# Packing high and low context parts into the half-empty last tile of a two-layer cross-attention kernel

## The edit

The 61 tokens of the last tile stand twice among its 128 rows: rows 0 to 60 and rows 64 to 124. The keys are loaded twice, so that the exponentials come out twice. `eh` holds the high context part in rows 0 to 60 and the low part in rows 64 to 124; `el` holds the high part in rows 0 to 60 and zeros elsewhere. High probabilities by `eh` and low probabilities by `el` then make up the sum of the three products.

```diff
+LOW = 64
+TAIL = P * (NT - 1)
+LOADS = (8, 14)
@@ load_pair
             sp.dma_start(K["kb"][r0:r0 + DH * parts, n, 0:TXT[layer]], src).then_inc(loaded, 16)
+            if layer:
+                src = KS[bass.ds(2 * (k + o // B) + i, 1), o % B, 0:parts, :, TAIL:TXT[1]].rearrange("h j d k -> (h j d) k")
+                sp.dma_start(K["kb"][r0:r0 + DH * parts, n, TAIL + LOW:LOW + TXT[1]], src).then_inc(loaded, 16)
@@ prepare, v_pieces
-                return ((1, [vcut[0:rows, :, c, t, :, 0:DH] for c in range(2)],
+                at = ((0, 0), (LOW, 0), (0, 1)) if t == NT - 1 else ((0, 0), (0, 1))
+                return ((1, [vcut[r0:r0 + rows, :, c, t, :, 0:DH] for r0, c in at],
-                        (2, [vcut[0:rows, :, c, t, :, DH + 1:VW[1]] for c in range(2)], dots))
+                        (2, [vcut[r0:r0 + rows, :, c, t, :, DH + 1:VW[1]] for r0, c in at], dots))
@@ prepare, ScalarE
-                            for t0, t1, rows in ((0, NT - 1, P), (NT - 1, NT, TXT[1] - P * (NT - 1))):
-                                nc.scalar.activation(context_part(K["eh"], rows, b, t0, t1), e32[0:rows, t0:t1, :], ACT.Copy,
+                            for t0, t1, rows in ((0, NT - 1, P), (NT - 1, NT, TXT[1] - TAIL)):
+                                if t0:
+                                    nc.scalar.activation(context_part(K["el"], 0, rows, b, t0, t1), e32[0:rows, t0:t1, :], ACT.Copy,
+                                                         scale=scale[0:rows])
+                                nc.scalar.activation(context_part(K["eh"], 0, rows, b, t0, t1), e32[0:rows, t0:t1, :], ACT.Copy,
                                                      scale=scale[0:rows]).then_inc(eh_done, 1)
...
                             last = nc.scalar.activation(dst[0], src, ACT.Copy, scale=scales[0:rows, which:which + 1].bitcast(F32))
+                            if t == NT - 1:
+                                last = nc.scalar.activation(dst[2], src, ACT.Copy, scale=scales[0:rows, which:which + 1].bitcast(F32))
@@ prepare, GpSimd
+                last = nc.gpsimd.memset(vcut[0:TXT[1] - TAIL, :, 1, NT - 1, :, DH], 1.0)
@@ prepare, VectorE
-                            nc.vector.scalar_tensor_tensor(out=context_part(K["el"], rows, b, t0, t1), in0=e32[0:rows, t0:t1, :],
+                            low = context_part(K["eh"], LOW, rows, b, t0, t1) if t0 else context_part(K["el"], 0, rows, b, t0, t1)
+                            nc.vector.scalar_tensor_tensor(out=low, in0=e32[0:rows, t0:t1, :],
@@ attend, TensorE scores
-                        pe.wait_ge(kq_loaded[n], 128 * uses(k, o + d, RING))
+                        pe.wait_ge(kq_loaded[n], 16 * LOADS[layer] * uses(k, o + d, RING))
@@ attend, TensorE unit
                     pe.matmul(ps, hi, eh, start=(t == 0), stop=False)
-                    pe.matmul(ps, hi, el, start=False, stop=False)
-                    last = pe.matmul(ps, lo, eh, start=False, stop=(t == NT - 1))
+                    if t < NT - 1:
+                        pe.matmul(ps, hi, el, start=False, stop=False)
+                        last = pe.matmul(ps, lo, eh, start=False, stop=False)
+                    else:
+                        last = pe.matmul(ps, lo, el, start=False, stop=True)
@@ attend, VectorE
                         nc.vector.memset(kb[HALF * i:HALF * i + MROWS, :, TXT[0]:NV], 1.0)
+                        nc.vector.memset(kb[HALF * i:HALF * i + MROWS, :, TAIL + LOW:LOW + NV], 1.0)
```

More of the change, by code:

```diff
@@ L336, in copy_transposed, with context_part @@
                 copy(dst, src).then_inc(freed[n], 1)
-            def context_part(part, rows, b, t0, t1):
+            def context_part(part, r0, rows, b, t0, t1):
                 if isinstance(b, int):
-                    return part[0:rows, b, t0:t1, AT:AT + C]
-                return part[0:rows, bass.ds(b, 1), t0:t1, AT:AT + C].rearrange("p b t c -> p (b t) c")
+                    return part[r0:r0 + rows, b, t0:t1, AT:AT + C]
+                return part[r0:r0 + rows, bass.ds(b, 1), t0:t1, AT:AT + C].rearrange("p b t c -> p (b t) c")
             def v_pieces(n, t, rows):
                 dots = banks[n % 8][0:rows, 2 * D:2 * D + IP[1]].unsqueeze(1).unsqueeze(1).to_broadcast([rows, PAIRS, 2, IP[1]])
-                return ((1, [vcut[0:rows, :, c, t, :, 0:DH] for c in range(2)],
+                at = ((0, 0), (LOW, 0), (0, 1)) if t == NT - 1 else ((0, 0), (0, 1))
+                return ((1, [vcut[r0:r0 + rows, :, c, t, :, 0:DH] for r0, c in at],
                          banks[n % 8][0:rows, D:2 * D].rearrange("p (g i d) -> p g i d", g=PAIRS, i=2)),
-                        (2, [vcut[0:rows, :, c, t, :, DH + 1:VW[1]] for c in range(2)], dots))
+                        (2, [vcut[r0:r0 + rows, :, c, t, :, DH + 1:VW[1]] for r0, c in at], dots))
             @block.scalar
@@ L494, in batch @@
                             dve.wait_ge(eh_done, 2 * b + n - 4)
-                            nc.vector.scalar_tensor_tensor(out=context_part(K["el"], rows, b, t0, t1), in0=e32[0:rows, t0:t1, :],
+                            low = context_part(K["eh"], LOW, rows, b, t0, t1) if t0 else context_part(K["el"], 0, rows, b, t0, t1)
+                            nc.vector.scalar_tensor_tensor(out=low, in0=e32[0:rows, t0:t1, :],
                                                            scalar=scales[0:rows, 0:1].bitcast(F32),
-                                                           in1=context_part(K["eh"], rows, b, t0, t1), op0=ALU.mult, op1=ALU.subtract).then_inc(el_done, 1)
+                                                           in1=context_part(K["eh"], 0, rows, b, t0, t1), op0=ALU.mult, op1=ALU.subtract).then_inc(el_done, 1)
                     if first:
```

## The program it belongs to

```python
q = heads(hidden_states @ W_q)                       # B=4, S=256, H=20, Dh=8
k_t = heads(text_ehs @ W_k); v_t = heads(text_ehs @ W_v)   # 1597 tokens
probs_t = softmax(einsum('bhsd,bhtd->bhst', q, k_t) * attn_scale)
text_out = einsum('bhst,bhtd->bhsd', probs_t, v_t)
qsem = l2norm(einsum('bhst,bte->bhse', probs_t, text_ehs))   # e = 256
sem = einsum('bhse,bne->bhsn', qsem, l2norm(ip_ehs))         # 4 ip tokens
probs_ip = softmax(q @ k_ip * attn_scale + 0.5 * sem) * spatial_mask
out = (text_out + probs_ip @ v_ip) @ W_out + b_out + residual
```

## Baseline

| What | Before |
| --- | --- |
| Time, median of 3 runs | 1633.8 us (1633.62 to 1636.08) |
| Profiled execution | 1639.99 us |
| Its span | 1638.2 us |
| TensorE busy | 1484.0 us (91%), 13030 matmuls |
| VectorE busy | 1147.8 us (70%) |
| ScalarE busy | 1067.3 us (65%) |
| Granted TensorE clock, mean | 0.955 |

### Its profile

One profiled execution on the slowest core, in us unless ns is written; L12 is line 12 of the kernel. 1 busy time (PEld: TensorE's weight loads), 2 busy tenths in 40 slices (PEclk: granted clock), 3 DMA queues, 4 the chain that ended last, 5 costly groups with the idle time before them and its releaser, 6 DMA issues. The chain is left out here.

```text
span 1638.2 us, 37041 instructions
## 1 busy us (share of the span) xinstructions
PE 1484.0 (91%) x13030; PEld 923.9 (56%) x13030; DVE 1147.8 (70%) x1677; ACT 1067.3 (65%) x1880; POOL 179.5 (11%) x327
## 2 busy tenths in 40 slices
PE   6799778888888889499999999999999999999995
PEld 4455322222222235177677777767677777767774
DVE  5888777777777743777677676767677776767624
ACT  2455467777777772377677776767676776767742
POOL 4633300000000002000000000000000000000000
PEclk9999879999999997599999999999999999999996
DMA  4267831111111100301100001000111001100000
GB/s 146 95 185 207 201 93 49 47 47 47 47 47 47 49 18 23 96 24 28 28 27 23 19 27 28 27 15 27 28 27 28 15 27 28 27 23 23 6 1 16
DMA packets 72911, 80.46 MB, mean 49 GB/s; under 512 B 21528, under 2 KB 60044, under 8 KB 72796
## 3 DMA queue, kind: packets, MB, share of 16 engines
q1 hardware_dynamic: 72796, 78.72, 17.3%
HBM read 49.92 MB, written 28.75 MB: 48 GB/s over the span
## 5 line engine op out<-in xcount | busy, mean ns | idle before, releaser
L1142 DVE TENSOR_TENSOR pl<-pe,ph 128x1024 f16<-128x1024 f32 (+1 forms) x280 | 319.5, 1141 | 100.9 <-ACT ph L1075 98.6
L1072 ACT ACTIVATE pe<-ps_x 128x1024 f32<-128x1024 f32 x240 | 246.2, 1026 | 136.6 <-PE ps_x L965 131.7
L1127 DVE TENSOR_REDUCE mx<-ps_y 128x2 f32<-128x800 f32 (+2 forms) x240 | 236.2, 984 | 129.8 <-PE ps_y L917 129.6
L1003 PE MATMUL ps_v<-eh,pl 128*128 128x269 f16 x1040 | 292.5, 281 | 3.6 <-issue 3.6
L1001 PE MATMUL ps_v<-eh,ph 128*128 128x269 f16 x1040 | 294.6, 283 | 0.0
L1002 PE MATMUL ps_v<-el,ph 128*128 128x269 f16 x1040 | 293.5, 282 | 0.0
L1001 PE MATMUL ps_n<-eh,ph 128*128 128x269 f16 x1040 | 290.7, 279 | 0.0
L1002 PE MATMUL ps_n<-el,ph 128*128 128x269 f16 x1040 | 290.2, 279 | 0.0
L1003 PE MATMUL ps_n<-eh,pl 128*128 128x269 f16 x1040 | 289.2, 278 | 0.0
L1075 ACT CAST ph<-pe 128x1024 f16<-128x1024 f32 (+1 forms) x280 | 275.6, 984 | 8.9
L1127 DVE TENSOR_REDUCE mx<-ps_x 128x2 f32<-128x800 f32 x160 | 158.6, 991 | 123.7 <-PE ps_x L917 123.5
(11 more groups left out here) (305 smaller groups left out, 1828.0 us busy)
## 6 DMA issues: line engine op xcount, KB each, us to landing
v_cols<-vcut SPq DMA_DIRECT2D x4, 1690.0 KB, 13.6
vb<-v_cols SPq DMA_DIRECT2D x40, 169.0 KB, 2.3
e<-in_ctx SPq DMA_DIRECT2D x4, 1536.0 KB
kb<-k_parts SPq DMA_DIRECT2D x80, 74.9 KB
kb<-k_parts SPq DMA_DIRECT2D x80, 74.7 KB
k_parts<-kp SPq DMA_DIRECT2D x12, 400.0 KB
vb<-v_cols SPq DMA_DIRECT2D x40, 117.0 KB, 2.0
qb<-q_parts SPq DMA_DIRECT2D x160, 25.0 KB
```

Of the source, the lines that this page charges most:

```text
L1003: last = pe.matmul(ps, lo, eh, start=False, stop=(t == NT - 1))
L1072: nc.scalar.activation(dst, src, ACT.Exp, scale=SCALE).then_inc(exp_done, 1)
L1127: nc.vector.tensor_reduce(mx[:, (o + d) % 2, c, :], scores_bank(p)[:, :, 0:w], AX.X, ALU.max).then_inc(chunk_max, 1)
L1142: nc.vector.tensor_tensor(pl[:, o % 2, t0:t1, :], pe32[:, 0, t0:t1, :], ph[:, o % 2, t0:t1, :], ALU.subtract).then_inc(low_done, 1)
```

## Expected

TensorE was taken to set the pace in the second layer's attention. From 1633.8 us, 18.5 of saved products came off and 3.2 of costs went on: 1618.5, taken as 1617.5 us since costs may hide; range 1613.0 to 1622.0.

## Timing with the edit

Run time went down by 1.0%.

Seven runs of either kernel on the same chips gave a median of 1620.16 us after (1613.33 to 1626.97) and 1635.21 us before (1628.82 to 1642.68). The medians differ by 15.1 us. The ratio, which is taken over the same chips, is 0.9895 with a 95% interval from 0.9873 to 0.9917: 17.2 us less, give or take 3.6 us. The forecast was 1617.5 us, with 1613.0 to 1622.0 as the range.

What follows compares the result with a forecast made beforehand.

Steps and rivals of the forecast that it cites:

- The main cause: Second layer's attention, where TensorE sets the pace: 4 x 40 = 160 fewer products take 18.5 us off the path.
- The price of a product: TensorE's product stream in the second layer's attention: each product costs 0.1157 us between starts, not its 280 ns pipeline length.
- TensorE's 5.4 us of idle time put down to issue: Second layer's attention: TensorE busy 293.56 of 300 us, its idle time put down to issue and to no other engine.
- The cuts on ScalarE: Three more ScalarE operations in each of four batches; perhaps half of 4 x 1.3 us shows: 2 us.
- The copied keys: Loads per pair go from 8 to 14: hidden in the steady state, some 1 us later at the layer's start.
- two added memsets: Two small memsets were forecast to cost under 0.3 us.
- VectorE and ScalarE: Second layer's attention: 6.8 us of slack in a pair's 22.8, so they should not set the pace at 22.3.
- The way to slower: Six small loads per pair hold up the key ring, TensorE starts pairs 1 us late: 1658 us; chance of slower 0.02.
- half of the costs might hide: Whole-kernel sum: lowered from 1618.5 to 1617.5 us because half of the costs may hide.

## Afterwards

### Why the prediction was right, point by point

**The main cause.** The kernel became faster because the change takes 4 matmuls out of each of 40 head pairs of the second layer, on TensorE, which sets the pace there. With those 160 products left out of the old kernel and nothing else changed, the second layer's attention took 872.1 us, in the changed kernel 873.0, and 892.3 to 894.4 in three profiles with all products. Against it stand 5.4 us of costs elsewhere, so 15.2 us net by the stages of the profiles; the timed ratio, 0.9895 (0.9873 to 0.9917), says 17.2 give or take 3.6.

**The price of a product, right.** The forecast took 0.1157 us, the distance of two starts, and not the 0.28 us that the profile gives as the length of one. A pair went from 22.06 to 21.60 us, 0.46 for four products; with 16 products out of each pair it was 20.21, 0.1156 each. Between the first and the last squared sum of ScalarE, which bound the stage, lie 39.75 pairs, so 18.4 us of 20.6 are these. The Trainium skill, TensorE: Matmul & The Clock Gate, section "Wait — 56ns, not 53.3ns?", gives a start-to-start distance of the columns over 2.4 GHz plus about 2.5 ns; for 269 columns that would be an estimate of 114.6 ns, and the trace agrees to within 1 ns, with 115.6 at a granted clock of 0.99 to 1.00.

**A term that was missing: the turns of the loop.** The step that fell short, within a forecast that held, is the sum of the stage as a multiple of the distance of two starts. The forecast read TensorE's 5.4 us of idle time put down to issue (time in which it waits for nothing that the profile shows) and priced any change of it at nothing. The loop holds four pairs, and each of the eight turns read in a profile costs about 3 us beyond a plain pair: 3.16, 2.97 and 2.88 us on average in the three profiles with all products, and 2.79, 2.67 and 2.73 in the three with 160 fewer. Eight times 0.27 is 2.2 us; with 18.4 that makes the 20.6 us. Some 1.3 of the 2.2 is the clock, and scatter: at a turn the granted clock sometimes fell to its lower level (0.91 as a mean of 20 us, else 1.00), which made the turn about 1 us longer, and this came 7 times in the three profiles with all products (4 and 2 of them in two profiles of the same old kernel) and 3 times in the three with 160 fewer. Profiles with one such fall each differ by 19.7 us (892.3 against 872.1 to 873.0). Whether fewer products shorten a turn at all is not shown. That the turns wait for the program's own instructions rests on this: with 640 products left out, the loop still turned but the long pairs were gone, the instruction transfers from 800 to 1440 us fell from 63 to none, and the kernel was 94 us faster where the products account for 74. Both changed together, and which engine's instructions are moved is not in the profile, so this cause is argued and not shown.

**The cuts on ScalarE, about right.** The forecast was 2 us. The preparation took 199.9, 199.2 and 199.4 us in the three kernels with the added cuts and 195.8 to 198.0 us in the four without: 2.6 us between the means. In the three the mean granted clock of the stage was 0.84 to 0.86, and in the others 0.88 to 0.89 but for one; that one had 0.86 and took 198.0 us, so up to 1 us of the 2.6 may be the clock, and whether the cuts lower it is not shown. In the last tile VectorE waits behind two operations of 0.40 and 0.35 us, as the forecast had it.

**The copied keys, right in place and too small in size.** The forecast said nothing per pair, and the attention bears it out: 873.0 us in the changed kernel, and 872.6 in the changed kernel with the copies of the keys taken out. It said 1 us at the start of the layer, on the ground that TensorE waits there anyway. The mean of the start was 66.3 us in two profiles with the copies and 63.5 in five without: 2.8 us. TensorE does wait there, but for this very queue: the six extra issues for the first pair stand ahead of the last stores of the queries, whose issue ends the block, and the way to them took 6.3 to 6.4 us in place of 4.0 to 4.6, 2.2 us more between the means. Another 0.5 us are two added memsets of VectorE behind the queue, for which TensorE waits too; the forecast had them at under 0.3. Together these are 2.7 of the 2.8 us. The kernel without the copies still has the memsets and took 63.6 us, inside the 62.9 to 64.0 of the others, so their 0.5 us is read from single instructions and not from the stage.

**VectorE and ScalarE, right.** The forecast gave them 6.8 us of slack in a pair and did not expect them to set the pace. Even at 20.21 us a pair, with 640 products left out, neither appears in TensorE's waits.

**The way to slower, rightly given little.** It needed the small loads to hold up the ring of key buffers by 1 us a pair. With all costs and the third product put back, a plain pair took 22.06 us as before.

**What stays open.** With all costs and the third product put back, so without the gain, the kernel was timed at 1.0059 (1.0038 to 1.0080) times the old one, 6.2 to 13.1 us, where the stages show 5.4. The same program timed against itself gave 0.9984 (0.9960 to 1.0008), and a stretch that no kernel changes, from the first layer's last copy to the second layer's input, took 24.4 us at a mean granted clock of 0.88 and 33.0 us at 0.62, so scatter of the clock may be the rest. Its mean over the whole program was 0.955 in the four executions with all costs and 0.958 in the seven of the old kernel beside them; whether the costs lower it was not shown. The sum of the forecast, 18.5 less 3.2 or 15.3 us, came so near to the 15.2 of the stages by luck: the gain of the attention was 2.1 us larger (20.6) and the costs were 2.2 us larger (5.4), and the two errors cancel. The further 1 us that the forecast took off because half of the costs might hide was not borne out: none of them came in smaller than forecast.

### What to carry to other kernels

Where one engine is a solid stream, price a removed instruction by the distance of two starts, read over a long run of them, and check it by leaving out several times as many. "The engine waits there anyway" is no ground for calling a cost hidden before it is known what it waits for: if it is the queue that gets the new work, the cost is whole. Look for idle time put down to issue that comes once per turn of a loop: it is part of the stage, and here it vanished when the loop became shorter. And before a difference of a few microseconds between two profiles is explained, compare the granted clock of the stage in both.

### What the runs showed of the hardware that was not expected

Two gaps at one turn of TensorE's loop, kernel before (timeline of TensorE; the idle time stands in brackets):

```profile
900.03 0.28 PE L1003 MATMUL ps_n<-eh,pl 128*128 128x269 f16 x1
901.90 0.39 PE L965 MATMUL ps_x<-qb,kb 50*128 50x256 bf16 x4 [1.60 <-issue]
...
905.08 0.29 PE L1003 MATMUL ps_v<-eh,pl 128*128 128x269 f16 x1 [1.02 <-issue]
```

In neither gap, of 1.60 and then 1.02 us, did TensorE wait for another engine or for data that the profile shows. The pair around it took 24.93 us, 2.87 more than a plain one. In the whole profile there were 97 instruction transfers with 1.59 MB, so 16.4 KB each; 96 in the changed kernel; and 24 with 0.39 MB when the loop of four pairs had 64 matmuls fewer. There the turns cost nothing, and about 24 us fell away beside the 74 us of the products. At some turns the granted clock fell as well, behind the first gap, and such a turn cost about 1 us more.

The Trainium skill, Advanced Engine Details and Errata, section "ISA Cache", gives TensorE an instruction store of 128 KB in lines of 16 KB. The size of the transfers agrees with the line; that a loop fits or does not fit into the store would fit these runs, but no run here shows at what length it turns.
